# The work ahead of the first scores in another order, and the transposition of the maxima behind value products

## What was changed

The first half of x is loaded in four tiles with a semaphore each. On VectorE each half is normalised right after its own statistics, the ternary weight is made around the second normalisation, the weight remainders move behind the low parts and updates that they stood among, and three statistics and normalisations of b 1 move behind or into the loop. ScalarE scales all eight columns before it makes the first two high weights. The steps of the second feed-forward move back by four, the writes of the columns and of the mask rows move behind later steps of the loop, and the transposition of the maxima stands one step earlier, at the end of the step, behind the value products.

```diff
@@ -172,6 +172,7 @@
         s_wh = sem("s_wh")
         s_wl = sem("s_wl")
         s_x = [each(f"s_x{bl}_") for bl in range(BLOCKS)]
+        s_xtile = [sem(f"s_xtile{r}") for r in range(4)]
         s_link = sem("s_link")
         s_aggr = sem("s_aggr")
         s_var = sem("s_var")
@@ -300,11 +301,12 @@
             return (s[0], s[2]) if s and s[3] == 4 * s[2] + 3 else None
 
 
-        Y1_STEP = [3 + n for n in range(8)]
-        F1_STEP = [13 + 3 * r for r in range(8)]
-        S2_STEP = [26, 38]
-        N2_STEP = [30, 42]
-        X_STEP = [32 + n for n in range(4)] + [44 + n for n in range(4)]
+        SECOND = 5
+        Y1_STEP = [7 + n for n in range(8)]
+        F1_STEP = [17 + 3 * r for r in range(8)]
+        S2_STEP = [30, 42]
+        N2_STEP = [34, 46]
+        X_STEP = [36 + n for n in range(4)] + [48 + n for n in range(4)]
 
         S3_STEP = [O0_START + 43, O0_START + 91]
         N3_STEP = [O0_START + 47, O0_START + 95]
@@ -367,7 +369,8 @@
                 sp.wait_ge(s_up3[b], r + 1)
                 sp.dma_start(out[b, r * P:(r + 1) * P, :], resid[b][r // 4][:, r % 4, :]).then_inc(s_out, 16)
 
-            load_x(0, 0)
+            for r in range(4):
+                sp.dma_start(rows[0][:, r, :], x[0, r * P:(r + 1) * P, :]).then_inc(s_xtile[r], 16)
             sp.dma_start(wf_s, w_f.rearrange("(a p) o -> p a o", p=P)).then_inc(s_w[4], 16)
             load_x(0, 1)
             load_w(0, w_q)
@@ -412,13 +415,13 @@
                 for bl in range(BLOCKS):
                     if k == F1_STEP[4 * bl + 3] + 6:
                         residual_out(1, bl)
-                    if k == X_STEP[4 * bl + 3] + 4:
+                    if k == STEPS + 16 + 6 * bl:
                         columns_out(bl)
                     if k == STEPS * 3 + 24 + 24 * bl:
                         columns_in(bl)
                     if k == STEPS * 7 + 24 + 24 * bl:
                         context_in(bl)
-                if k == X_STEP[7] + 4:
+                if k == STEPS + 10:
                     sp.wait_ge(s_wl, 4)
                     sp.wait_ge(s_xtr[1], 8)
                     mask_rows(1, SETS)
@@ -458,9 +461,8 @@
                 pool.tensor_tensor(rstd[:, b, cols], var_e[:, b, cols], half_neg[:, :], ALU.pow).then_inc(s_rstd, 1)
 
             rstd_of(0, 0, 1)
-            rstd_of(0, 1, 2)
             pool.wait_ge(s_bias, 32)
-            pool.wait_ge(s_rstd, 2)
+            pool.wait_ge(s_rstd, 1)
             pool.tensor_scalar(bias_rows[0:1, :], cf[0:1, :], -1.0, None, ALU.mult).then_inc(s_brow, 1)
             pool.wait_ge(s_brow, 1)
             pool.tensor_scalar(cf[32:33, :], cf[32:33, :], -1.0, None, ALU.mult).then_inc(s_brow, 1)
@@ -469,10 +471,11 @@
             pool.wait_ge(s_brow, 3)
             pool.tensor_tensor(bias_rows[32:33, :], cf[32:33, :], bias_rows[32:33, :], ALU.subtract).then_inc(s_brow, 1)
             pool.wait_ge(s_brow, 4)
-            rstd_of(1, 0, 3)
-            rstd_of(0, 0, 4)
-            rstd_of(1, 1, 5)
-            rstd_of(0, 1, 6)
+            rstd_of(0, 1, 2)
+            rstd_of(0, 0, 3)
+            rstd_of(0, 1, 4)
+            rstd_of(1, 0, 5)
+            rstd_of(1, 1, 6)
             roots = 6
             lows = 0
             for k in range(LAST_STEP):
@@ -566,17 +569,17 @@
                 nc.scalar.activation(col_h[b][:, c2, bl * HALF:(bl + 1) * HALF], x_bank[b][n][:, :], ACT.Copy).then_inc(s_xh[b], 1)
 
             cc = 0
-            weight_high(0)
-            weight_high(1)
             act.wait_ge(s_const, 16 * 4)
             for n in range(8):
                 columns1(0, n)
+            weight_high(0)
+            weight_high(1)
             weight_high(2)
             weight_high(3)
             for n in range(4):
                 x_high(0, n)
             for k in range(LAST_STEP):
-                if k == 2:
+                if k == SECOND + 1:
                     for n in range(4, 8):
                         x_high(0, n)
                 for n in range(8):
@@ -651,6 +654,8 @@
             def statistics(b, bl, n, mul, add, src):
 
                 for r in range(4):
+                    if n == 1:
+                        dve.wait_ge(s_xtile[r], 16)
                     last = nc.vector.bn_stats(stats[:, 4 * bl + r, :], src[:, r, :])
                     last = last.then_inc(s_link, 1)
                     links[0] += 1
@@ -701,7 +706,7 @@
                 dve.wait_ge(s_w[4], 16)
                 nc.vector.tensor_reduce(sums[:, 0:1], wf_s, AX.XY, ALU.add, apply_absolute_value=True).then_inc(s_abs, 1)
 
-            def ternary():
+            def ternary_above():
                 dve.wait_ge(s_tot, 1)
                 nc.vector.tensor_scalar(sums[:, 1:2], pp[:, 0:1], 1.0 / (C * C), Q_EPS, ALU.mult, ALU.add).then_inc(s_abs, 1)
                 dve.wait_ge(s_abs, 2)
@@ -709,6 +714,8 @@
                 nc.vector.tensor_scalar(sums[:, 3:4], sums[:, 1:2], -0.5, None, ALU.mult).then_inc(s_abs, 1)
                 dve.wait_ge(s_abs, 4)
                 nc.vector.tensor_scalar(wtg, wf_s, sums[:, 2:3], None, ALU.is_gt).then_inc(s_abs, 1)
+
+            def ternary_below():
                 dve.wait_ge(s_abs, 5)
                 nc.vector.scalar_tensor_tensor(wt[:, :, :], wf_s, sums[:, 3:4], wtg, ALU.is_lt, ALU.subtract).then_inc(s_tern, 1)
 
@@ -724,44 +731,54 @@
             ONCE = (1.0, LN_EPS)
             blocks = [[rows[b][:, 4 * bl:4 * bl + 4, :] for bl in range(BLOCKS)] for b in range(BATCH)]
 
-            dve.wait_ge(s_x[0][0], 16)
             statistics(0, 0, 1, *TWICE, blocks[0][0])
             weight_scale()
+            normalize(0, 0, 1, blocks[0][0], y1[0][0], s_y1[0])
             dve.wait_ge(s_x[1][0], 16)
             statistics(0, 1, 2, *TWICE, blocks[0][1])
-            ternary()
-            normalize(0, 0, 1, blocks[0][0], y1[0][0], s_y1[0])
+            ternary_above()
             normalize(0, 1, 2, blocks[0][1], y1[0][1], s_y1[0])
+            ternary_below()
+            dve.wait_ge(s_tern, 1)
             for n in range(8):
                 f_low(n, f1[0], xh, xl, s_f1[0], s_fl1[0])
-                weight_low(n // 4, n % 4)
-            dve.wait_ge(s_x[0][1], 16)
-            statistics(1, 0, 3, *TWICE, blocks[1][0])
-            for r in range(4):
-                ffn_update(r, f1_bank[0], blocks[0], s_ffn1[0], s_up1[0])
-                weight_low(2, r)
+            ffn_update(0, f1_bank[0], blocks[0], s_ffn1[0], s_up1[0])
+            ffn_update(1, f1_bank[0], blocks[0], s_ffn1[0], s_up1[0])
+            for n in range(2):
+                weight_low(0, n)
+            ffn_update(2, f1_bank[0], blocks[0], s_ffn1[0], s_up1[0])
+            for n in range(2, 4):
+                weight_low(0, n)
+            ffn_update(3, f1_bank[0], blocks[0], s_ffn1[0], s_up1[0])
             dve.wait_ge(s_up1[0], 4)
-            statistics(0, 0, 4, *ONCE, blocks[0][0])
-            dve.wait_ge(s_x[1][1], 16)
-            statistics(1, 1, 5, *TWICE, blocks[1][1])
+            statistics(0, 0, 3, *ONCE, blocks[0][0])
+            for n in range(4):
+                weight_low(1, n)
             dve.wait_ge(s_ytr1[0], 4)
-            normalize(0, 0, 4, blocks[0][0], y1[0][0], s_y2[0])
+            normalize(0, 0, 3, blocks[0][0], y1[0][0], s_y2[0])
             for r in range(4, 8):
                 ffn_update(r, f1_bank[0], blocks[0], s_ffn1[0], s_up1[0])
-                weight_low(3, r - 4)
             dve.wait_ge(s_up1[0], 8)
-            statistics(0, 1, 6, *ONCE, blocks[0][1])
+            statistics(0, 1, 4, *ONCE, blocks[0][1])
             for n in range(4):
                 x_low(0, n)
+            for n in range(4):
+                weight_low(2, n)
             dve.wait_ge(s_ytr1[0], 8)
-            normalize(0, 1, 6, blocks[0][1], y1[0][1], s_y2[0])
-            normalize(1, 0, 6, blocks[1][0], y1[1][0], s_y1[1])
+            normalize(0, 1, 4, blocks[0][1], y1[0][1], s_y2[0])
+            dve.wait_ge(s_x[0][1], 16)
+            statistics(1, 0, 5, *TWICE, blocks[1][0])
             for k in range(LAST_STEP):
-                if k == 1:
-                    normalize(1, 1, 6, blocks[1][1], y1[1][1], s_y1[1])
-                if k == 3:
+                if k == 2:
+                    normalize(1, 0, 5, blocks[1][0], y1[1][0], s_y1[1])
+                    dve.wait_ge(s_x[1][1], 16)
+                    statistics(1, 1, 6, *TWICE, blocks[1][1])
+                if k == SECOND + 2:
                     for n in range(4, 8):
                         x_low(0, n)
+                    normalize(1, 1, 6, blocks[1][1], y1[1][1], s_y1[1])
+                if 16 <= k < 20:
+                    weight_low(3, k - 16)
                 for n in range(8):
                     if k == Y1_STEP[n] + 2:
                         f_low(n, f1[1], ch, cl, s_f1[1], s_fl1[1])
@@ -887,7 +904,7 @@
             xp, wp = (xh, xl), (wh, wl)
             evacuated = 0
             for k in range(LAST_STEP):
-                if k == 1:
```

(15 more changed lines are left out.)

## The program it belongs to

```python
B, T, C, H, D = 2, 1024, 512, 16, 32

def ffn(x):                      # ternary weight, its own layernorm inside
    xn = layernorm(x, gamma, beta)
    return xn @ ternary_quantize(weight).T + bias

def attn(x):                     # q and k with rope, causal in blocks of 64
    q, k, v = x @ w_q.T, x @ w_k.T, x @ w_v.T
    s = where(tok_mask, rope(q) @ rope(k).T / sqrt(D), -inf)
    return (softmax(s) @ v) @ w_o.T

x = x + 0.5 * ffn(_layernorm(x))
x = x + attn(_layernorm(x))
x = x + 0.5 * ffn(_layernorm(x))
```

## Where the time went without the edit

| what | us |
|---|---|
| median of 3 runs (lowest, highest) | 645.0 (644.71, 647.46) |
| profiled execution: its own time | 645.08 |
| profiled execution: its span | 643.3 |
| TensorE matmuls busy in the span | 575.6 |
| VectorE, ScalarE, GpSimd busy | 400.7, 318.4, 239.6 |

### One profiled run, no edit

How to read it: one execution, slowest core, us unless ns; L and a number is a source line. 1 busy time by engine, 2 the same in 40 slices (tenths; PEclk the granted TensorE clock), 3 DMA queues, 4 the chain that set the end, 5 groups by cost and what they waited for, 6 DMA issues and landing times.

```text
span 643.3 us, 10070 instructions
## 1 busy us (share of the span) xinstructions
PE 575.6 (89%) x3586; PEld 219.8 (34%) x3586; DVE 400.7 (62%) x782; ACT 318.4 (49%) x629; POOL 239.6 (37%) x200
## 2 busy tenths in 40 slices
PE   0483899869969999999999999999999999999876
PEld 0432545424423233233233233233333223333432
DVE  5999515616877667667667667667657842331572
ACT  1731722312226656656656656657645548572421
POOL 1511053563656547546546546546600100000100
PEclk9995889998979999999999999999999999999997
DMA  9921013550322125322223115415310003100011
GB/s 321 337 76 65 1 50 115 180 158 25 100 74 75 51 76 172 116 66 95 73 59 122 51 51 164 149 50 162 118 51 2 2 0 132 50 18 34 34 66 65
DMA packets 43553, 57.95 MB, mean 90 GB/s; under 512 B 3478, under 2 KB 34326, under 8 KB 42480
## 3 DMA queue, kind: packets, MB, share of 16 engines
q1 hardware_dynamic: 42924, 57.21, 26.7%
q10 hardware_dynamic: 580, 0.11, 0.1%
HBM read 32.01 MB, written 25.17 MB: 89 GB/s over the span
## 4 chain that ended last, share of the span: by engine, by line
PE 77%; DVE 13%; ACT 5%; issue 3%; DMA 2%; POOL 0%; SPq 0%; ACTq 0%; DVEq 0%
PE bank L901 13%; PE bank L944 12%; PE bank L1043 11%; PE bank L1033 11%; PE bank L927 10%; PE bank L855 6%; PE bank L981 5%; PE bank L865 5%; DVE stats L654 3%; ACT big L541 2%; DMA rows<-in_L_attn_x_dram 2%; DVE big L669 2%; PE bank L845 2%; DVE rmax L796 1%; ACT xh L540 1%
## 5 line engine op out<-in xcount | busy, mean ns | idle before, releaser
L796 DVE TENSOR_REDUCE rmax<-bank 128x1 f32<-128x512 f32 (+3 forms) x384 | 202.7, 553 | 128.0 <-PE bank L927 123.8
L606 ACT ACTIVATE big<-bank 128x512 f32<-128x512 f32 (+3 forms) x384 | 182.2, 490 | 151.4 <-PE bank L901 146.9
L927 PE MATMUL bank<-kst,qst 104*128 104x512 f16 (+3 forms) x384 | 126.2, 331 | 13.2 <-issue 10.2
L901 PE MATMUL bank<-qst,kst 106*128 106x512 f16 (+3 forms) x384 | 126.6, 331 | 1.6 <-ACT big L606 1.6
L499 POOL TENSOR_TENSOR rot<-t,sin_s 64x512 f32<-64x512 f32 x64 | 81.7, 1276 | 117.5 <-ACT t L599 114.9
L901 PEld LDWEIGHTS bank<-qst,kst 106*128 106x128 f16 x384 | 36.7, 96 | 137.5 <-ACT big L606 74.2
L1043 PE MATMUL bank<-big,rows 128*32 128x512 f32 (+3 forms) x768 | 81.8, 498 | 0.0
L1033 PE MATMUL bank<-big,ones 128*32 128x512 f32 (+3 forms) x768 | 81.8, 498 | 0.0
L508 POOL TENSOR_TENSOR rhl<-t,rhl 128x512 f16<-128x512 f32 x32 | 37.0, 1156 | 62.9 <-ACT rhl L620 62.9
L944 PE MATMUL bank<-xh,wh 128*128 128x512 f16 x128 | 50.0, 391 | 8.9 <-DVE xl L690 6.5
L927 PEld LDWEIGHTS bank<-kst,qst 104*128 104x128 f16 x384 | 37.8, 98 | 44.1 <-issue 14.9
(11 more groups left out here) (106 smaller groups left out, 674.6 us busy)
## 6 DMA issues: line engine op xcount, KB each, us to landing
spread<-rhl SPq DMA_DIRECT2D x32, 256.0 KB, 2.2
qst<-spread SPq DMA_DIRECT2D x16, 384.0 KB, 3.7
kst<-spread SPq DMA_DIRECT2D x16, 384.0 KB, 3.8
rows<-in_L_attn_x_dram SPq DMA_DIRECT2D x4, 1024.0 KB, 12.5
x<-rows SPq DMA_DIRECT2D x4, 1024.0 KB, 4.8
spread<-rhl SPq DMA_DIRECT2D x32, 128.0 KB, 2.1
xh<-ch SPq DMA_DIRECT2D x4, 512.0 KB, 4.2
xl<-cl SPq DMA_DIRECT2D x4, 512.0 KB, 5.4
```

The source lines that it names most:

```text
L606: nc.scalar.activation(probs[:, st % P_PLACES, h, 0:n], pb[u % 2][:, 0:n], ACT.Exp, scale=EXP_SCALE).then_inc(s_eb, 1)
L796: nc.vector.tensor_reduce(rmax[:, at:at + 1], a_bank(u)[:, 0:n], AX.X, ALU.max, negate=True).then_inc(s_max, 1)
L901: nc.tensor.matmul(pb[u % 2][:, 0:n], kst[0:ROWS_B, g % SETS, h, j * P:(j + 1) * P], qst[0:ROWS_B, g % SETS, h, q0:q0 + n], start=True, st ...
L927: nc.tensor.matmul(a_bank(u)[:, 0:n], qst[0:ROWS_A, g % SETS, h, i * P:(i + 1) * P], kst[0:ROWS_A, g % SETS, h, half * HALF:half * HALF + ...
```

## A guess before measuring

VectorE was taken to bound the kernel up to about 69 us, TensorE from 200 to 480 us. Terms summed as 645 - 12 - 3 - 4 = 626 us; the prediction was 627 us, range 619 to 635.

## On the chip

Change in run time: -1.4%.

The changed kernel took 636.51 us (median of 4, 635.06 to 638.70) against 644.91 of the kernel before: a ratio of 0.9864, 95% interval 0.982 to 0.9907, 8.4 us less. The profiled execution took 635.11 us, with a span of 633.3.

The account below looks back on a forecast made before the run.

Parts of the forecast that it names:

- a shorter wait before the upper scores: The 5.71 us hole before the upper scores, read as stacking of the last projected half; 3 us of it counted as gained.
- the term of 12: Work ahead of the scores: projections start 14 us earlier, part is given back at b 1's transpositions, 12 us gained.
- the term of 4: Transpositions of maxima behind already narrow value products: most of the tile-switch cost vanishes, 0.12 us for each of 32, 4 us.
- The transpositions of b 1's rows, forecast at 62 us: Point where TensorE stood at 69.5 us, behind b 1's normalisations and one statistic; placed at 62 us.
- The four steps that are already done by then: Four more steps done before b 1's transpositions at 62 us, counted as about 4.5 us of TensorE work.
- The later chain through products, statistics and X transpositions keeps its length: Behind b 1's transpositions, the later chain was claimed unchanged in length, leaving the 12 us gain intact.
- a wait of TensorE at these steps that would eat up the gain: Steps 48 to 59: b 1's late work delays the second feed-forward, low clock 0.82 lasts, 650 us; slower had chance 0.02.
- The first projection: 47 us forecast: Start of projections, which waited for low parts ending at 61.5 us; claimed near 47 us, 14 us earlier.
- The statistics and remainders: On VectorE ahead of the first half's low parts: two b 1 statistics and eight weight remainders leave, 6 + 4.8 us.
- earlier start and freer run 3 us were counted: No run label: ScalarE starts first-half columns before the ternary weight, no longer alternating with remainders; some 3 us more.

## Looking back

### Why the prediction was wrong

It forecast 627 us (619 to 635): 645 less 12 for earlier projections, 3 for a shorter wait before the upper scores (for the stacked keys) and 4 for the transposition of the row maxima, 626 by that sum. The kernel took 636.51. The direction was right; the term of 12 failed, in two places, and the term of 4 was too small.

**The main cause of the measured outcome: most of the 8.4 us are the transposition of the maxima.** With its place alone changed the kernel took 637.53 us against 644.82, 7.3 less. Taken the other way round, the changed kernel with the transposition in the same step but between products 128 columns wide took 641.82, 5.3 more than the 636.51. The two do not give the same size, so the reordering has the rest, 1.0 or 3.0 us. The mechanism was foreseen, the size was not: 0.12 us for each of 32 was forecast, 0.21 measured (6.4 us from the first to the last, in 31 intervals). Nearly all of both distances vanishes, the 0.09 us by which the transposition starts late and the 0.10 by which what follows does, not most of one. The Trainium skill, page TensorEngine Tiling (Array Packing), section Key Properties, says that changing the tiling mode drains TensorE, but not changing the tile within a mode. The distances fit it: the transposition has 16 stationary columns, the value products 32, and behind them it costs no extra start. That the two share a mode no run shows by itself.

**The term of 12: 0.2 us of it was left at the first scores.** Read from the two profiled executions, the difference of 11.8 comes from these places. The transpositions of b 1's rows, forecast at 62 us, came at 68.1: 6.1 lost. From there to the last residual update it took 44.3 us instead of 46.6: 2.3 won. The chain behind that update grew by 3.1, and the steps behind it took 2.7 longer for the lower clock. The four steps that are already done by then were counted as 4.5 us of work; the 15 steps before the first scores took 10.9 us in the kernel before, and the 11 that are left take 8.5 at the full clock, so they were worth 2.4: 2.1 lost. The early part differs by up to 3 us between profiled executions, so these shares are good to some 1 or 2 us, but neither the late start nor the collision below is the whole.

**"The later chain through products, statistics and X transpositions keeps its length": it did not, and this is the step that failed outright.** From the last residual update to the X transpositions (those that make b 1's columns for the projections) it was 7.8 us before and 10.9 after. The change puts the second normalisation of b 1 at the same moment as the rotation of the fourth projected half. VectorE's operation on a tile then takes 1.48 us instead of 0.54, four of them 5.8 us. TensorE waits 6.0 us instead of 2.4, its granted clock then falls, with matmuls 0.43 us apart (1.2 GHz) where they were 0.22 (2.4 GHz), and the 11 steps up to the first scores take 11.2 us. With GpSimd made to wait for the normalisation, nothing else changed, the tile takes 0.54 us again, the clock stays at 1.00, the 11 steps take 8.5 us and the kernel takes 630.51 us. That is 14.3 us under the kernel before where the change gave 8.4, and within the range that was forecast.

The forecast did name a wait of TensorE at these steps that would eat up the gain, but by b 1's work being late and with a clock of 0.82 that lasts through the products. The wait came; its cause was the meeting of two engines, and the granted clock was 0.93 from 60 to 90 us and 1.00 from 90 to 110, and fell to 0.66 only behind the wait.

The Trainium skill, page SBUF — State Buffer, section Who interferes with whom, says that VectorE's tensor_scalar can take a port pair that it shares with GpSimd, and that an operation holds it to its end while the other blocks. By that rule four operations beside four of GpSimd would take about 4 x (0.54 + 1.31) = 7.4 us at most, an estimate from the runs' durations; 5.8 were measured, with GpSimd's operations about as long as ever. So the trace agrees for one side only: VectorE is held up, GpSimd is not. That it is the port, no run here separates.

**The first projection: 47 us forecast, 52.4 measured.** The statistics and remainders did leave its path. But the low parts of the first feed-forward, for whose earlier start and freer run 3 us were counted, started only 1.2 us earlier (24.3 instead of 25.5). And the sum had VectorE alone: the first of the eight products of the first feed-forward starts at 26.9 us and the second 3.4 us behind it, the others at 1.94 us each, so VectorE stood idle for 2.6 us waiting for the first two and then had their updates late. The first normalisation took 3.3 us where others of four tiles take 1.9, beside GpSimd's preparation of the bias. That looks like the same collision in small, but not a new one: in the kernel before the first eight tiles took 6.2 us beside the same preparation. What is late there is late at the transpositions of b 1's rows, where VectorE's own list still decides. Two statistics of b 1 and four weight remainders stand in between, where the forecast had one statistic; the stretch took 15.8 us against 15 forecast.

**The wait for the stacked keys: 3 us less forecast, 1.9 measured** (5.8 to 3.9). Taking the column writes from in front of it was not enough. The mask rows are now issued just ahead, and the transfer takes 6.2 us where it took 3.7. With the column writes held until it had landed, it still took 6.0 (635.68 us for the kernel). With the mask rows behind it and nothing else changed, it took 5.7 and the kernel 634.82, not told apart from the changed kernel. With the mask rows behind it and the rotation held, it took 5.1 and the kernel 627.74 us. The cause of the rest stays open.

With both repairs the same order of work comes to 17.1 us under the kernel before, where 18 were forecast. That the sizes agree so well is partly luck, since the first projection was still some 5 us late and the transposition was worth up to 3 more than was counted. What the repairs won back was lost at meetings of engines, and of transfers, that a sum along one engine does not show.

### What to carry to other kernels

When steps are moved, look at what comes to stand beside them on the other engines: here a normalisation on VectorE that met elementwise work on GpSimd took nearly three times as long, and the wait of 6.0 us on TensorE was paid again in its clock, with 2.7 us. Where the wait was 2.1 us, the clock stayed at 1.00. A gain at an early landmark is not a gain until the landmarks behind it show it; compare the starts of the same work in both traces, one by one. On TensorE a narrow transposition was cheapest beside other narrow work: try that place first.

### What the runs showed of the hardware that was not expected

- The price of a transposition of 16 columns depends on its neighbours: 0.21 us less behind value products 32 stationary columns wide than between products 128 wide. The work itself is some 0.06 us, the distance behind scores that also move 128 columns.
- VectorE's normalisation of a 128x512 f32 tile takes 0.54 us alone and 1.48 us beside GpSimd's tensor_tensor, whose own time stays at 1.3 us. It is 1.30 us for the one tile of the kernel before that met one operation of GpSimd. Operations of GpSimd on a single partition do it too: beside them the first normalisation's tiles took 0.54 to 1.37 us.
- The early part is not the same from run to run: in six profiled executions with the same order of work up to there, the last residual update of b 1 came between 111.3 and 114.5 us. Single spans therefore don't tell differences of 1 to 3 us apart. The length of the short chain behind it does: 10.9 us in all four with the collision, 7.0 in both without.
